# A Mamba-2 layer with two MLPs: scaling the decays by dt on ScalarE, and the second norm's weight behind the transpose

**Profiler page.** One profiled execution on the slowest core, in us unless ns is written; L12 is line 12 of the kernel. 1 busy time (PEld: TensorE's weight loads), 2 busy tenths in 40 slices (PEclk: granted clock), 3 DMA queues, 4 the chain that ended last, 5 costly groups with the idle time before them and its releaser, 6 DMA issues.

```text
span 506.9 us, 6048 instructions
## 1 busy us (share of the span) xinstructions
PE 491.9 (97%) x2229; PEld 393.2 (78%) x2229; DVE 222.2 (44%) x356; ACT 156.2 (31%) x251; POOL 181.8 (36%) x178
## 2 busy tenths in 40 slices
PE   7999999999899999999999999999999999999995
PEld 6978767666578888888888888788788888888884
DVE  4787996799861111111111163222776221222453
ACT  6558555332322121211212152222213433332000
POOL 5424799679641121303112031111223343333010
PEclk9989999999999999999999999999999999999999
DMA  8320242000005523224152324330000000000111
GB/s 300 120 84 1 83 154 101 1 0 1 1 0 147 153 69 102 72 73 116 40 157 64 94 72 128 95 87 8 1 1 0 1 0 1 0 1 1 62 43 62
DMA packets 32470, 31.63 MB, mean 62 GB/s; under 512 B 15552, under 2 KB 25792, under 8 KB 32448
## 3 DMA queue, kind: packets, MB, share of 16 engines
q1 hardware_dynamic: 32448, 31.34, 20.0%
HBM read 27.06 MB, written 4.26 MB: 62 GB/s over the span
## 4 chain that ended last, share of the span: by engine, by line
PE 82%; DVE 6%; issue 4%; POOL 3%; ACT 2%; DMA 1%; SPq 0%; POOLq 0%; DVEq 0%; ACTq 0%
PE ps L769 18%; PE ps L770 18%; PE ps L771 18%; PE ps L1043 8%; PE ps L1044 8%; PE ps L1075 3%; PE ps L1073 3%; DVE xn L1089 1%; POOL RH L421 1%; DVE yg L1243 1%; PE ps L777 1%; DMA xr<-x_rows 1%; POOL RL L423 1%; DVE AL L1316 1%; DVE S L1230 1%
## 5 line engine op out<-in xcount | busy, mean ns | idle before, releaser
L769 PE MATMUL ps<-AH,WH 128*128 128x512 f32 (+1 forms) x320 | 123.9, 387 | 1.1 <-DVE AL L297 1.1
L770 PE MATMUL ps<-AL,WH 128*128 128x512 f32 (+1 forms) x320 | 123.1, 385 | 0.0
L771 PE MATMUL ps<-AH,WL 128*128 128x512 f32 (+1 forms) x320 | 121.5, 380 | 0.0
L513 POOL TENSOR_TENSOR WL<-wraw,WH 128x1024 fp32r<-128x1024 f32 x18 | 43.2, 2403 | 153.5 <-ACT WH L688 119.3
L1288 DVE TENSOR_TENSOR hraw<-gbuf,ps 128x512 f32 (+1 forms) x28 | 19.2, 687 | 122.5 <-PE ps L771 122.5
L769 PEld LDWEIGHTS ps<-AH,WH 128*128 128x128 f32 x320 | 60.4, 189 | 15.1 <-issue 2.0
L771 PEld LDWEIGHTS ps<-AH,WL 128*128 128x128 f32 x320 | 60.5, 189 | 12.2
L1043 PE MATMUL ps<-AH,GU 128*128 128x512 f32 (+1 forms) x184 | 69.8, 384 | 0.0
L1044 PE MATMUL ps<-AL,GU 128*128 128x512 f32 (+1 forms) x184 | 69.4, 381 | 0.0
L770 PEld LDWEIGHTS ps<-AL,WH 128*128 128x128 f32 x320 | 60.6, 189 | 11.1 <-issue 0.2
L522 POOL TENSOR_TENSOR FL<-gbuf,FH 128x512 fp32r<-128x512 f32 x22 | 28.4, 1292 | 50.6 <-ACT FH L750 50.6
(11 more groups left out here) (148 smaller groups left out, 688.7 us busy)
## 6 DMA issues: line engine op xcount, KB each, us to landing
wraw<-w_stream SPq DMA_DIRECT2D x25, 512.0 KB, 3.6
GU<-gu_table SPq DMA_DIRECT2D x64, 88.0 KB, 3.2
out<-xr SPq DMA_DIRECT2D x8, 256.0 KB, 2.0
xr<-x_rows SPq DMA_DIRECT2D x3, 512.0 KB, 6.6
oraw<-oct_raw SPq DMA_DIRECT2D x1, 1056.0 KB, 9.7
wraw<-w_out SPq DMA_DIRECT2D x2, 512.0 KB, 3.4
DN<-dn_table SPq DMA_DIRECT2D x32, 32.0 KB, 1.9
gu_table<-tpos SPq DMA_DIRECT2D x2, 352.0 KB, 4.1
```

Source lines behind the costliest of these rows:

```text
L513: pool.tensor_tensor(WL[:, slot, :], wraw[:, slot, :], f(WH[:, slot, :]), ALU.subtract).then_inc(w_lo, 1)
L769: pe.matmul(out_ap, sH, mH, start=start, stop=False)
L770: pe.matmul(out_ap, sH, mL, start=False, stop=False)
L771: return pe.matmul(out_ap, sL, mH, start=False, stop=stop)
```

**Old kernel.**

| what | value |
|---|---|
| median of 3 runs | 507.75 us (506.97 to 507.91) |
| profiled execution | 508.72 us, its span 506.9 us |
| TensorE matmuls, busy over the span | 491.9 us (97%) |
| VectorE / ScalarE / GpSimd | 222.2 us (44%) / 156.2 us (31%) / 181.8 us (36%) |
| 98 to 112 us: PE, DVE, ACT, POOL busy of 14.00 | 14.00, 11.58, 5.00, 10.73 us |
| 112 to 127 us: the same of 15.00 | 14.13, 14.18, 4.19, 13.39 us |
| 127 to 143.4 us: the same of 16.40 | 14.57, 13.54, 5.75, 9.36 us |
| granted TensorE clock | 0.995 over the span, 1.00 in the scan |

**Reference program.**

```python
def rmsnorm(x, w):
    return x * rsqrt(mean(x * x, -1) + 1e-5) * w

dt = softplus(dt + dt_bias);  a = -exp(A_log) * dt
cs = cumsum(a)                                    # within a chunk of 128 tokens
Ldec = where(tril, exp(cs[q] - cs[k]), 0)         # decay from token k to token q
att  = einsum('qn,kn->qk', C, B) * Ldec
Yd   = einsum('qk,kp->qp', att, X * dt[k])
states = sum_q exp(cs[-1] - cs[q]) * B[q] (x) (X[q] * dt[q])
Yo   = C @ previous_state * exp(cs)
y = (Yd + Yo + D * X) * silu(z)
h  = x + y @ w_out.T
h2 = rmsnorm(h, ln2_w)
mlp = silu(h2 @ gate_w.T) * (h2 @ up_w.T) @ down_w.T
```

**Change tried.** The second factor of the scaled rows of the norm, the weight `ln2_w`, lay along the rows (`ln_row[:, 1, :]`). It is now held with the model dimension on the partitions, in four columns of the parameter block, and applied where the transposed rows are read from PSUM: ScalarE writes the high half in four pieces with a scale per partition, VectorE the low half in four pieces. The rows are scaled by their rstd alone, on ScalarE. ScalarE also multiplies the decays by dt, in place, four heads a tile: tiles 0 and 1 within the last silus of z, tile k+2 at the end of step k. VectorE's attention is then one product of 128x512.

```diff
+            def decay_dt(c):
+                if c == 0:
+                    act.wait_ge(ends, 1)
+                for h in range(HEADS):
+                    ins = act.activation(LT[:, c, h, :], LT[:, c, h, :], ACT.Copy, scale=dt[:, c, h:h + 1])
+                ins.then_inc(lt_dt, 1)
+
+            def rows2_of(i):
+                act.wait_ge(r2, i + 1)
+                if i >= 2:
+                    act.wait_ge(tr2, i - 1)
+                act.activation(xn[:, i % 2, :], hrow[:, i % 2, :], ACT.Copy, scale=rstd[:, 1, i:i + 1]
+                               ).then_inc(xn2, 1)
+
+            def hi2_of(i):
+                act.wait_ge(tr2, i + 1)
+                for t in range(KT):
+                    ins = act.activation(AH[:, t, tile(i)], ps[7][:, tile(t)], ACT.Copy,
+                                         scale=par[:, C_LN2 + t:C_LN2 + t + 1])
+                ins.then_inc(hi2, 1)
...
             for u in range(CONV_UNITS, IN_UNITS):
                 z_silu(u)
+                if u >= IN_UNITS - 2:
+                    decay_dt(u - (IN_UNITS - 2))
...
             for k in range(TILES):
                 if k >= 3:
-                    hi_of(act, k - 3, tr2, hi2, ps[7])
+                    hi2_of(k - 3)
                 if k + 1 < TILES:
                     rows_xb(k + 1)
+                if k >= 2:
+                    rows2_of(k - 2)
                 act.wait_ge(y_gate, k + 1)
...
                     norm2(k - 1)
                 if k in (1, 2):
                     w_hi_of(IN_BLOCKS + k - 1)
+                if k + 2 < TILES:
+                    decay_dt(k + 2)
...
             def attention(c):
                 dve.wait_ge(cb_ps, c + 1)
...
-                for h in range(HEADS):
-                    ins = dve.scalar_tensor_tensor(out=LT[:, c, h, :], in0=ps[3][:, tile(h)],
-                                                   scalar=dt[:, c, h:h + 1], in1=LT[:, c, h, :],
-                                                   op0=ALU.mult, op1=ALU.mult)
-                ins.then_inc(att, 1)
+                dve.wait_ge(lt_dt, c + 1)
+                dve.tensor_tensor(LT[:, c].rearrange("p h q -> p (h q)"), ps[3][:, :],
+                                  LT[:, c].rearrange("p h q -> p (h q)"), ALU.mult).then_inc(att, 1)
...
-            def norm2(i):
-                scaled_rows(i, hrow[:, i % 2, :], 1, r2, xn2)
+            def lo2_of(i):
+                dve.wait_ge(hi2, i + 1)
+                for t in range(KT):
+                    ins = dve.scalar_tensor_tensor(out=AL[:, t, tile(i)], in0=ps[7][:, tile(t)],
+                                                   scalar=par[:, C_LN2 + t:C_LN2 + t + 1],
+                                                   in1=f(AH[:, t, tile(i)]), op0=ALU.mult, op1=ALU.subtract)
+                ins.then_inc(lo2, 1)
...
                 if k >= 3:
-                    lo_of(dve, k - 3, hi2, lo2, ps[7])
-                if k >= 2:
-                    norm2(k - 2)
+                    lo2_of(k - 3)
                 y_of(k)
                 state(k)
                 if k >= 1:
                     h_of(k - 1)
```

More of the change, by code:

```diff
@@ L56 @@
 C_WDT = C_DTB + HEADS
-C_END = C_WDT + KT * HEADS
+C_LN2 = C_WDT + KT * HEADS
+C_END = C_LN2 + KT
 def octonion_signs():
@@ L113, in build @@
         par = sb("par", [P, C_END], F32, mix)
-        ln_row = sb("ln_row", [P, 2, D], F32, mix)
+        ln_row = sb("ln_row", [P, D], F32, mix)
         WOH = sb("WOH", [P, KT, D], F32R, mix)
@@ L177, in build @@
         w0_in, w0_hi, w0_lo = sem("w0_in"), sem("w0_hi"), sem("w0_lo")
-        par_in, ln_in = sem("par_in"), [sem("ln_in1"), sem("ln_in2")]
+        par_in, ln_in = sem("par_in"), sem("ln_in")
         w_in = [sem(f"w_in{n}") for n in range(2)]
@@ L196, in build @@
         r_made, lt_ps, ec_ps, xb_ps, cb_ps = (sem(n) for n in ("r_made", "lt_ps", "ec_ps", "xb_ps", "cb_ps"))
-        lt_masked = sem("lt_masked")
+        lt_masked, lt_dt = sem("lt_masked"), sem("lt_dt")
         lt_exp, ec_exp, xb_rows, att, ends = (sem(n) for n in ("lt_exp", "ec_exp", "xb_rows", "att", "ends"))
@@ L317, in _ @@
                 sync.dma_start(xr[:, n, :], x_rows[tile(n), :]).then_inc(x_first[n], 16)
-            sync.dma_start(ln_row[:, 0, :], ln_rows[:, 0, :]).then_inc(ln_in[0], 16)
+            sync.dma_start(ln_row[:, :], ln_rows).then_inc(ln_in, 16)
             sync.dma_start(wraw[:, 0, 0:D], w_stream[0, :, 0:D]).then_inc(w0_in, 16)
@@ L327, in _ @@
             sync.dma_start(oraw[:, :, :], oct_raw.rearrange("m p n -> p m n")).then_inc(oct_in, 16)
-            sync.dma_start(ln_row[:, 1, :], ln_rows[:, 1, :]).then_inc(ln_in[1], 16)
             for n in range(2, IN_BLOCKS):
@@ L671, in _ @@
                     w_hi_of(IN_BLOCKS + k - 1)
-            hi_of(act, TILES - 3, tr2, hi2, ps[7])
+                if k + 2 < TILES:
+                    decay_dt(k + 2)
+            hi2_of(TILES - 3)
+            rows2_of(TILES - 2)
             norm2(TILES - 1)
-            hi_of(act, TILES - 2, tr2, hi2, ps[7])
+            hi2_of(TILES - 2)
+            rows2_of(TILES - 1)
             def gate(t, r):
@@ L690, in _ @@
             gate(0, 0)
-            hi_of(act, TILES - 1, tr2, hi2, ps[7])
+            hi2_of(TILES - 1)
             gate(0, 1)
@@ L1081, in _, with scaled_rows @@
         def _(dve):
-            def scaled_rows(i, rows, which, r, made):
-                dve.wait_ge(r, i + 1)
-                if which == 0 and i >= 2:
+            def scaled_rows(i):
+                dve.wait_ge(r1, i + 1)
+                if i >= 2:
                     dve.wait_ge(tr1, i - 1)
[L1087 to L1092, removed]
+                dve.scalar_tensor_tensor(out=xn[:, i % 2, :], in0=xr[:, i, :], scalar=rstd[:, 0, i:i + 1],
+                                         in1=ln_row[:, :], op0=ALU.mult, op1=ALU.mult).then_inc(xn1, 1)
+            dve.wait_ge(ln_in, 16)
             for i in range(0, TILES, 2):
-                scaled_rows(i, xr[:, i, :], 0, r1, xn1)
-                scaled_rows(i + 1, xr[:, i + 1, :], 0, r1, xn1)
+                scaled_rows(i)
+                scaled_rows(i + 1)
                 if i == 0:
@@ L1108, in _ @@
             dve.wait_ge(par_in, 16)
-            wdt_raw = par[:, C_WDT:C_END].rearrange("p (t h) -> p t h", t=KT)
+            wdt_raw = par[:, C_WDT:C_LN2].rearrange("p (t h) -> p t h", t=KT)
             dve.tensor_copy(wdt[:, :, 0, :], wdt_raw).then_inc(wdt_hi, 1)
@@ L1259, in _ @@
             dve.wait_ge(conv_act, CONV_UNITS)
-            dve.wait_ge(ln_in[1], 16)
-            def norm2(i):
-                scaled_rows(i, hrow[:, i % 2, :], 1, r2, xn2)
+            def lo2_of(i):
[5 more added lines that the diff above has]
+                ins.then_inc(lo2, 1)
             attention(0)
@@ L1276, in _ @@
                     h_of(k - 1)
-            lo_of(dve, TILES - 3, hi2, lo2, ps[7])
-            norm2(TILES - 2)
+            lo2_of(TILES - 3)
             h_of(TILES - 1)
-            lo_of(dve, TILES - 2, hi2, lo2, ps[7])
-            norm2(TILES - 1)
+            lo2_of(TILES - 2)
             def make_unit(t, r):
@@ L1293, in _ @@
             make_unit(0, 0)
-            lo_of(dve, TILES - 1, hi2, lo2, ps[7])
+            lo2_of(TILES - 1)
             make_unit(0, 1)
@@ L1416 @@
         w_in[2 * D + 2 * P:].reshape(HEADS, KT, P).transpose(2, 1, 0).reshape(P, KT * HEADS),
+        np.asarray(L0_attn_ln2_w).reshape(KT, P).T,
     ], 1))
-    ln_rows = c(np.stack([rows(L0_attn_ln1_w), rows(L0_attn_ln2_w)], 1))
+    ln_rows = c(rows(L0_attn_ln1_w))
     def padded(w, axis):
```

**Effect.** The edit hardly moved the run time (+0.37%).

The changed kernel took 510.08 us (median of 22 executions, 507.71 to 513.76), the kernel before 508.06 us beside it. The ratio is 1.0037, with a 95% interval of 1.0019 to 1.0055: slower by 0.37%, where 505.0 us was forecast. The executions lie on no single level: the six fastest of the changed kernel average 507.96 us and the six fastest of before 507.24, so by its fastest executions it is 0.7 us slower. The rest of the median's rise comes from a wider spread, which is taken up further down.

A forecast was written before the change was run, and what follows sets the result against it. TensorE and VectorE were taken as almost level in the scan, with TensorE alone behind it, so its idle time there counts. About 3 us gained at the last y, 2.7 kept, gave 505.0 us, range 502.3 to 507.8.

The forecast's parts named there:

- this order: Scan: ScalarE scales tile k+2's decays behind tile k-1's squares, giving back most of VectorE's gain of about 1.5 us per tile.
- strongest way to the other side: Scan: ScalarE's small pieces cost 0.3 us, chains grow 0.8 us over six tiles, about 509.5 us; slower by over 0.2%: 0.14.
- the price of the chain from the end of h to the next y: Scan: squares 0.75, decays 0.8, high halves 0.8, low half 1.1, about 3.5 us with semaphores, against 3.4 to 4.2 before.
- 0.5 to 1 us of gain in each late tile: Late scan tiles: one product takes 0.7 us where scaled rows took 1.6 to 1.9, until TensorE's work of about 7 us limits.
- The price of 0.2: ScalarE in the scan: 0.2 us per small piece, 0.8 us for four of 128 columns, estimated from 512 and 256 columns.
- 2.7 us earlier: End of the scan: following the tiles gave about 3 us gained at the last y, of which 2.7 was kept.
- the weight cast of 1.0 us: Tiles 1 and 2 of the scan: a weight cast of 1.0 us also stands in the new chain.
- TensorE's gap ahead of the carried state's matmuls: Scan: TensorE waits 0.76 us for the state before one tile's carried matmuls, with a like gap in most carried tiles.

**Why the prediction was wrong.**

**The main cause.** The change has two halves. One takes the second norm's weight out of VectorE's scaled rows and applies it behind the transposition; alone, it took 2.95 us off the scan (61.30 to 58.35 us, time ratio to the kernel before 0.9961). The other lets ScalarE scale the decays by dt; alone, it put 4.68 us on (65.98 us, ratio 1.0096). Together they made the scan 0.4 us longer: the second half gave the first one's gain back. The reason is a place in an order. ScalarE scales the decays of tile k+2 behind the sum of squares, which waits for h, and VectorE wants them straight after the same h. Attention waits for them 19.9 us in the changed kernel's scan, against 5.8 us for TensorE before. With that one call moved ahead of ScalarE's wait for the gate of y, and the same work, the scan fell from 61.67 us to 58.70 and the ratio from 1.0021 to 0.9962. Behind the first half the decays cost 3.3 us and not 4.7. The trace of the decays' half alone shows one reason: that kernel still had the two-operand scaled rows on VectorE, and in one tile they ran into GpSimd's work and took 2.63 us.

**What was right.** The prediction named this order, and said that it gives most of the gain back. It also named, as its strongest way to the other side, that ScalarE's small pieces would cost 0.3 us each and not 0.2, with 509.5 us as the time. That price is near the measured 0.29 and 0.25, and that is the side on which the time ended. That 509.5 lies so near to the median of 510.08 is partly luck: only 0.4 us of the median's rise of 2.0 lie in the scan.

**The step that failed** is the price of the chain from the end of h to the next y: "squares 0.75, decays 0.8, high halves 0.8, low half 1.1: about 3.5 us". By starts it measured squares 0.63, decays 1.16, high halves 1.17 with the semaphore, low half 1.03: 4.0 us. The four decays took 0.29 us each and the four high halves 0.25. These two terms together were priced 0.7 us too low, and the chain as a whole 0.5, since squares and low half came out a little shorter. This is the very chain that sets y, and the forecast counted on 0.5 to 1 us of gain in each late tile. In the tile near 130 us the step from the start of h to y came out at 4.70 us where it was 4.05.

The price of 0.2 was drawn as a line from instructions of 512 and 256 columns down to 128. Those take no scale per partition; the new pieces do. That such a scale costs time stands in two rows of the changed kernel, both of 512 columns out of SBUF, the first with it and the second without:

```profile
133.43 0.73 ACT L645 ACTIVATE xn<-hrow,rstd 128x512 f32<-128x512 f32 x1
136.24 0.63 ACT L695 ACTIVATE AH<-yg 128x512 fp32r<-128x512 f32 x1 [2.08 <-DVE yg L1276]
```

These 0.10 us on top of the line's 0.18 give 0.28 us (an estimate from these rows and those of 512 and 256 columns), near the measured 0.25 and 0.29. No run has small pieces without the scale, so how much is the scale and how much the size is not shown.

The Trainium skill, page "VectorE: DVE Perf Modes", section on the TRN2 errata, gives ScalarE 224 cycles and one for each column from SBUF and 172 from PSUM, at 1.2 GHz: estimated from the page, 0.29 and 0.25 us for 128 columns. The trace agrees with both to the hundredth where pieces follow each other, from start to start; a single piece lasted 0.39 and 0.36 us. By the page's figures the chain would have come to 4.0 us.

**The sum of the scan.** The forecast had the last y, and so the scan, 2.7 us earlier; it came 0.4 us later. These 3.1 us can be laid out from the rows of both kernels. The six chains from the end of h to y measured 2.8 us more than the prediction's own terms give. These terms never gave the whole gain: added up over the six tiles (with the weight cast of 1.0 us in two of them and no decays in the last), they save 1.4 us and not 2.7, since in two late tiles the new 3.5 us stand against 3.4 before. The start of the scan, up to the first h, grew by 0.5 us, for which there was no term: attention of tile 0 waits 3.6 us and that of tile 1 2.6 us for their decays, where they had waited 2.4 and 2.5 us for TensorE; y of tile 0 comes 0.35 us later after the first transposition (6.52 us and 6.17), and y of tile 1 another 0.6. And 1.5 us came back, again without a term: the gate of y had run into GpSimd's weight split in two tiles (1.71 us each before), and the later y met only the split's end (1.17 and 0.70). One premise was off as well: TensorE's gap ahead of the carried state's matmuls is not in most carried tiles but in three of six, 0.62, 0.76 and 0.66 us.

**The rest of the median.** The scan accounts for 0.4 us, the six fastest executions for 0.7, the median for 2.0. What is more came from single executions. Of twelve of the changed kernel at a granted clock of 0.998 or more, six took 507.7 to 508.4 us, two 509.1 and 510.0, and four 510.7 to 511.6; of 48 executions of the kernel before whose clock is known, none at 0.997 or more took over 508.5. In one profiled execution of the kernel with the first half of the change alone, the first MLP's matmuls came every 233 ns and not every 229, 2.9 us in all. That the changed kernel's long executions are the same thing is argued from the size alone: in its profile these matmuls come every 229 ns. The cause is not known. The prediction had nothing of this.

**A rival that fell.** The profile after shows the first norm's weight rows landing 1.7 us later (VectorE starts on them at 6.81 us and not at 5.09), and this load was changed. But with that load as in the change, one packed block, and nothing else, the kernel before took 508.21 us (ratio 1.0008, interval 0.9993 to 1.0023). With the old load in the changed kernel VectorE still started at 6.37 us, and in the kernel with the decays' half alone, whose loads are all those of before, at 6.21. So the start moves by over a us without a change of the loads.

**What to carry to other kernels.**

Work moved to an engine that is mostly idle is free only if its place in that engine's order is: look for the wait that stands ahead of it, and ask who needs the result at that moment. Here the same instructions cost 3.3 us behind one wait and 0.35 us ahead of another. Price a small instruction by a row of its own size and with the same operands, and not by a line through larger ones; four pieces pay the difference four times. And add the new chain up tile by tile against the old one before counting a gain: here that sum gave half of what was forecast.

**What the runs showed of the hardware.**

A VectorE instruction with two operands in SBUF did not finish while GpSimd ran one of its own that had begun first. In the kernel where only the decays' half was changed, the scaled rows of the norm began at 125.95 us, GpSimd's weight split ran to 128.04, and the rows ended at 128.58, 0.5 us later. In the kernel before, the gate of y that began at 125.86 us ended at 127.57, and the split at 127.01: 0.6 us again. Started 0.16 us ahead of a split, the same scaled rows took 0.76 us, and the split took 2.85 us where it took 2.38 in the next tile:

```profile
117.96 0.76 DVE L1101 SCALAR_TENSOR_TENSOR xn<-hrow,rstd,ln_row 128x512 f32<-128x512 f32 x1
118.12 2.85 POOL L393 TENSOR_TENSOR WL<-wraw,WH 128x1024 fp32r<-128x1024 f32 x1
```

The Trainium skill, page "SBUF — State Buffer", section "Who interferes with whom", says that a VectorE instruction with two SBUF inputs contends with a GpSimd instruction that reads SBUF, and calls the shared ports an exclusive lock; the trace agrees, with 2.63 us against 0.76.

With one operand in SBUF, in the kernel with the weight behind the transposition and the rows scaled on VectorE, the rows took 0.48 us in five tiles of eight, but they are not free of GpSimd either. In one tile they began at 99.92 us, just behind a product of GpSimd that ran to 101.12, and ended at 101.40, after 1.48 us:

```profile
99.92 1.48 DVE L1297 TENSOR_SCALAR xn<-hrow,rstd 128x512 f32<-128x512 f32 x1 [0.17 <-POOL rstd L402]
99.85 1.27 POOL L268 TENSOR_TENSOR xr<-xr,hrow 128x512 f32<-128x512 f32 x1
```

At a granted clock of 1.00, and with no idle time, matmuls of 512 columns ran at two paces, every 229 ns and every 233 ns. From 160 to 298 us it was the one or the other throughout an execution (233 in one profile of nine); from 300 to 350 us, with the weights stationary, it was 233 in all nine.
